# Layer 3's last sweep by seven half-width products for each 2x2 square of adjacency tiles

## The chip, the cores and the metric

One NeuronCore of a Trainium2 chip runs the kernel. The metric is device time in microseconds of one execution. TensorE (PE) multiplies; VectorE (DVE), ScalarE (ACT) and GpSimd (POOL) do elementwise work; SyncE (SP), ACT and POOL also issue DMAs.

## The reference, cut to what matters

Four graph layers run over 4096 nodes with 128 features and one adjacency `adj` (4096 x 4096, fp32, multiplied as a dense matrix). Each layer is normalised, passed through ReLU and added back. The change touches the fourth layer (index 3):

```python
a_hat = adj + eye(n)
d_inv_sqrt = rsqrt(sum(a_hat, axis=1))
out = (d_inv_sqrt[:, None] * a_hat * d_inv_sqrt[None, :]) @ (h @ weight) + bias
x = x + out                      # h = relu(layernorm(x)), n = 4096, 128 features
```

The kernel multiplies `a_hat` by the scaled `h` first and by `weight` afterwards. In all, five passes over the adjacency are needed: layer 0, layer 1 twice, layer 2 (on weights made from the adjacency), layer 3.

## The kernel before

The adjacency is cut into 8 x 8 tiles of 512 x 512. A tile is 1 MB, stored transposed, and lies in SBUF as 128 partitions x (4 blocks x 512). A *product* of tile (i, j) takes four matmuls (line 1310), one for each block of 128 nodes of panel j: the stationary operand is 128 nodes x 128 features, the moving one 128 nodes x 512 nodes of panel i, and the sum stands transposed in one PSUM bank (128 features x 512 nodes). Five passes make 320 products.

A *sweep* goes through tiles once and uses a tile for two layers where it can: the "main" product belongs to the layer that is being finished, the "chain" product of the same tile to the layer that comes next. Chain sums leave PSUM by ScalarE into `partial` (line 868), and the main sum is added to them when its row is done (`main_evacuate`, line 1163). In the sweep of layer 2 the chain products are those of layer 3 below the diagonal (j < i), but for tile (7, 6). The last sweep does what is left of layer 3, row by row: the 36 tiles on and above the diagonal and tile (7, 6), in all 37 products. On a diagonal tile VectorE first adds the identity (`add_ones`, line 1236), two products ahead (`ONES_AHEAD`).

A row that is complete goes from PSUM to `sums_t`, one product later through the dense matmuls with `weight` (line 1325, four blocks), then VectorE adds `bias3` to x (line 1220), scales, adds x (line 1227) and ACT issues the store. The last row does this in two halves (lines 1156, 1158, 1317, 1203, 1211).

The order of all of it is written by `Planner`: `sweeps()` lists the tiles, `product` emits a product, `run_due` emits the steps of rows that are due, `radial_steps` places layer 2's elementwise work and `add_ones`, and `tile_loads` gives each tile one of 9 slots (3 more lie in `weights`, used in the first sweeps only) and puts its load behind the last use of the tile that held the slot. Each engine then goes through the same list of steps in order and waits on semaphores. SP issues every tile load (line 775); POOL has nothing to do in the last sweep.

```python
    l2 = [(i, j, True, j < i and (i, j) != LAST_BUT_ONE) for i, j in turn]
    l3 = [(i, j, True, False) for i in up for j in range(i, NP)]
    l3[-1:-1] = [(*LAST_BUT_ONE, True, False)]
```

Of the kernel before, what the change touches and what calls it, by code (L numbers as in the profile page):

```python
# [27 lines left out]
P = 128  # L28
N = 4096
PANEL = 512  # L30
NP = N // PANEL
# [6 lines left out]
ONES_AHEAD = 2  # L38
# [20 lines left out]
LAST_BUT_ONE = (NP - 1, NP - 2)  # L59
# [47 lines left out]
def sweeps():  # L107

    up = range(NP)
    fresh_last = lambda i, rest: [*range(i - 1), *rest, *range(max(i - 1, 0), i)]  # L110
    rows = [(i, j, False, j <= i or early_layer0(i, j)) for i in up
            for j in ([0] if i == 1 else []) + fresh_last(i, range(NP - 1, i, -1))[:7 if i != 1 else 6] + [i]]
    parted = [t for t in rows if t[0] in PARTED and t[1] == 0]
    rows = [t for t in rows if t not in parted]
    rows[NP:NP] = parted
    l0 = [(i, j, True, False) for i in up for j in range(i + 1, NP) if not early_layer0(i, j)]

    l1a = [(i, j, True, False) for j in up for i in (0, 1)] + [(1, 0, False, True)]
# [5 lines left out]
    l2 = [(i, j, True, j < i and (i, j) != LAST_BUT_ONE) for i, j in turn]  # L124
    l3 = [(i, j, True, False) for i in up for j in range(i, NP)]
    l3[-1:-1] = [(*LAST_BUT_ONE, True, False)]
    return [(None, L0, rows), (L0, None, l0), (L1A, L1B, l1a), (L1B, L2, l1b), (L2, L3, l2), (L3, None, l3)]
# [27 lines left out]
class Planner:  # L155
    def __init__(self):
        self.steps, self.visits = [], []
        self.tick = 0
        self.count = dict.fromkeys(["product", "main", "chain", "spill", "small", "norm", "first_norms", "result", "biased"], 0)
# [7 lines left out]
        self.size = {}  # L167

# [17 lines left out]
    def stage(self, panel):  # L186
# [3 lines left out]
        if what == "dense":  # L190
# [3 lines left out]
            self.readers["ev"][panel.ev] = s.e  # L194
# [13 lines left out]
        elif what == "untranspose":  # L208
            if layer == "batch_norm" and i == 0:
                panel.e_first = self.small("untranspose_first", layer=layer, i=i, ev=panel.ev).e  # L210
            panel.e = self.small("untranspose", layer=layer, i=i, ev=panel.ev, ready=panel.ready).e
            self.readers["ev"][panel.ev] = panel.e
        elif what == "bn_apply":
            ev = self.take("ev")
            panel.ev, panel.ready = ev["ev"], ("bn_applied", i + 1)
            self.emit("bn_apply", i=i, **ev)
        elif what == "norm":
            s = self.emit("norm", layer=layer, i=i, norm=self.count["norm"], rows=None, e=None)
            self.count["norm"] += 1
# [11 lines left out]
            made_by = ("norm", s.norm)  # L231
        elif what == "scale":
# [110 lines left out]
    def product(self, v, layer, i, j, kind):  # L343
        self.need(layer, j)
        key = (kind, layer, i)
        if key not in self.groups:
# [8 lines left out]
            free = [b for b in free if b not in taken]  # L355
            bank = min(free, key=lambda b: (b[0] != kind, self.bank_used.get(b, 0)))
# [4 lines left out]
        if (layer, i, j) == (L3, NP - 1, NP - 1):  # L361
            self.emit("result_bias", i=i)
# [25 lines left out]
        elif layer == L0:  # L388
            self.emit("layer0_evacuate", i=i, bank=g.bank, k=k, chain_count=self.made["partial", layer, i])
        else:  # L390
# [3 lines left out]
            self.begin(layer, i, self.tick, ready=("main", n), **ev)  # L394

    def radial_steps(self):
# [55 lines left out]
        for n, s in enumerate(s for s in products if s.layer == L3 and s.i == s.j):  # L452
            s.ones = n + 1
            place(s.k - ONES_AHEAD, -1, Step("add_ones", visit=s.visit, i=s.i, j=s.j))

        steps, due = [], []
        for s in self.steps:
            if s.kind == "product":
                steps += due
                due = [step for _, step in sorted(at.get(s.k, []), key=lambda t: t[0])]  # L460
# [3 lines left out]
    def tile_loads(self):  # L464

        first, last = {}, {}
        for v in self.visits:
            v.k = v.radial = v.added = v.parted = 0
        for t, s in enumerate(self.steps):
            uses_tile = s.kind in ("row_add", "row_part", "radial_seed", "radial_newton", "radial_mask", "add_ones") or s.kind == "product" and s.layer != L2  # L470
# [16 lines left out]
        loads, at = {}, -1  # L487
        in_slot, turns = [None] * (TILE_SLOTS + S_SLOTS), [0] * (TILE_SLOTS + S_SLOTS)
        for v, visit in enumerate(self.visits):
            if v not in first:  # L490

                continue

            slots = range(TILE_SLOTS + (S_SLOTS if v < self.first_visits else v < self.layer0_visits))
# [16 lines left out]
    def run(self):  # L511
# [9 lines left out]
        for n, (main, chain, tiles) in enumerate(all_sweeps):  # L521
# [12 lines left out]
            self.run_due()  # L534
            for i, j, m, ch in tiles:
# [16 lines left out]
        while self.open or self.late:  # L552
            self.tick += 1
            self.run_due()
        self.radial_steps()
# [4 lines left out]
def graph_layers_kernel(nc, x_in, adj_in, w0, b0, gamma, beta, w1, b1, w2, b2, mu, sigma, w3, b3, out):  # L560
# [3 lines left out]
    steps, visits = Planner().run()  # L564

    with ExitStack() as ctx:
# [64 lines left out]

        def by_block(ap):
# [53 lines left out]
        stored = [sem("stored_0"), sem("stored_1")]  # L686
        stored_last = sem("stored_last")
# [62 lines left out]
        def _(sp):  # L750
# [5 lines left out]
            for s in steps:  # L756
                if s.kind == "load":
                    v = visits[s.visit]
                    if v.before is not None:
# [6 lines left out]
                        if old.parted:  # L766
                            sp.wait_ge(parts_made, old.parted)
                        if old.radial:
# [17 lines left out]
        def _(pool):  # L786
# [8 lines left out]
            for s in steps:  # L795
# [47 lines left out]
        def _(act):  # L843
# [15 lines left out]
            for s in steps:  # L859
# [18 lines left out]
                elif s.kind == "degrees":  # L878
# [6 lines left out]
                    for n in range(B * s.i, B * s.i + B):  # L885
                        nc.scalar.activation(operand_of[L0][:, n, :], support0[:, n, :], ACT.Copy, scale=d0[:, n:n + 1])\  # L886
                            .then_inc(operand0_ready, 1)
                elif s.kind == "degree_rows":
# [97 lines left out]
        def _(dve):  # L986
# [65 lines left out]
            for s in steps:  # L1052
# [78 lines left out]
                elif s.kind == "batch_norm":  # L1131
# [16 lines left out]
                    nc.vector.tensor_copy(bias3[:, :], small[s.bank][:, 0:P]).then_inc(small_taken[s.bank], 1)  # L1148
                elif s.kind == "main_evacuate":
# [51 lines left out]
                elif s.kind == "result_bias":  # L1201
                    xs = x[:, blocks, :]
                    then(nc.vector.tensor_tensor(xs, xs, bias3[:, :].unsqueeze(1).broadcast_to([P, B, P]), ALU.add))
                elif s.kind == "dense" and ends_by_halves(s.layer, s.i):

                    dve.wait_ge(stored[s.result % 2], 16 * (s.result // 2))
# [8 lines left out]
                elif s.kind == "dense" and s.layer == L3:  # L1215

                    xs = x[:, blocks, :]
                    if s.result == 0:
                        wait_taken(dve, s.bias3)
                    then(nc.vector.tensor_tensor(xs, xs, bias3[:, :].unsqueeze(1).broadcast_to([P, B, P]), ALU.add))  # L1220
# [34 lines left out]
        def _(pe):  # L1255
# [10 lines left out]
            def wait_sums(ready):  # L1266

                what, n = ready
                if what == "main":
                    pe.wait_ge(main_taken, n + 1)  # L1270
                else:
# [4 lines left out]
            for s in steps:  # L1276
# [3 lines left out]
                if s.kind == "product":  # L1280
# [17 lines left out]
                    if s.first and evacuations:  # L1298

                        pe.wait_ge({"main": main_taken, "chain": chain_taken, "spill": spill_taken}[group], evacuations)  # L1300
                    bank = banks[s.bank]
                    for b in range(B):
# [5 lines left out]
                        elif by_half and b == HALF:  # L1308
                            wait_operand(s.operand)
                        last = nc.tensor.matmul(bank[:, :], operand_of[s.layer][:, B * s.j + b, :], moving[:, b, :],  # L1310
                                                start=s.first and b == 0, stop=s.last and b == B - 1)
                    last.then_inc(products_done, 1)
# [8 lines left out]
                elif s.kind == "dense":  # L1321

                    wait_sums(s.ready)
                    for b in range(HALF if s.e_first is not None else 0, B):
                        last = nc.tensor.matmul(small[s.bank][:, b * P:b * P + P],  # L1325
                                                sums_t[:, s.ev % 2, b * P:b * P + P],
# [80 lines left out]
```

## Time and profile before

| | |
|---|---|
| median of 3 runs | 1231.91 us (1230.74, 1231.91, 3241.09) |
| profiled execution, its own time | 1230.79 us |
| its span, first to last instruction | 1229.1 us |
| PE busy | 1173.7 us, 95% |
| VectorE busy | 749.0 us, 61% |
| ScalarE busy | 627.2 us, 51% |
| GpSimd busy | 100.6 us, 8% |
| mean granted TensorE clock | 0.985 of full speed |

One of the three runs, 3241.09 us, lies far from the two others. "Busy" is the union of an engine's instructions; a matmul's record covers its way through the array, so records overlap and the distance from start to start is what a matmul costs. Each fp32 matmul of the source stands as two records, each with its own weight load (PEld).

### The profile page before, as it was taken

Reading aid. Unit: us, or ns where it says so; the run is one execution under the profiler, and the core shown is the slowest. Engines: PE = TensorE matmul, PEld = TensorE weight load, DVE = VectorE, ACT = ScalarE, POOL = GpSimd, SP = SyncE. Lnnn points to the kernel's source line nnn. Section 1 sums busy time; section 2 is a strip of 40 time slices with the busy share of each in tenths; the row PEclk is TensorE's granted clock in tenths of the full one; section 3 lists DMA queues with packets and bytes.
Section 4 is the critical chain, followed back from the end, with each engine's and each line's share of the span. In section 5 each row is a group of like instructions: output and inputs, shape, how many; then the busy total and the mean of one; then the engine's idle time right before and its main releaser. Section 6 shows DMA issues by size and latency. Waiting matters only on the chain.

```text
span 1229.1 us, 8800 instructions
## 1 busy us (share of the span) xinstructions
PE 1173.7 (95%) x3077; PEld 549.3 (45%) x3077; DVE 749.0 (61%) x831; ACT 627.2 (51%) x483; POOL 100.6 (8%) x77
## 2 busy tenths in 40 slices
PE   1879999998999999999999999999999999999998
PEld 1434544444444444444445444444444444444444
DVE  6899981125866666667655777787466767731113
ACT  2222210003968888778758677988238486710000
POOL 2132200011400000000010000000111000000000
PEclk8889999998999999999999999999999999999999
DMA  9999987974697796578798454555765665658871
GB/s 360 420 420 421 420 349 261 372 273 170 228 407 293 288 358 272 208 276 330 282 386 347 153 184 158 171 210 198 287 256 214 267 231 202 223 207 309 304 273 34
DMA packets 52288, 338.69 MB, mean 276 GB/s; under 512 B 5749, under 2 KB 10774, under 8 KB 12054
## 3 DMA queue, kind: packets, MB, share of 16 engines
q1 hardware_dynamic: 42336, 303.06, 65.3%
q10 hardware_dynamic: 9910, 35.08, 7.1%
q8 instruction: 25, 0.41, 0.1%
q14 instruction: 17, 0.14, 0.0%
HBM read 305.60 MB, written 32.52 MB: 275 GB/s over the span
## 4 chain that ended last, share of the span: by engine, by line
PE 85%; DVE 6%; ACT 3%; DMA 3%; issue 2%; POOL 0%; SPq 0%; DVEq 0%; ACTq 0%
PE main L1310 52%; PE chain L1310 29%; DMA tiles<-in_adj_dram 2%; PE small L1325 2%; DVE weights L1243 1%; DVE recips L1245 1%; ACT recips L965 1%; DVE recips L1065 1%; DVE weights L1250 1%; DMA weights<-in_adj_dram 1%; PE small L1352 1%; ACT recips L966 1%; PE main L1360 1%; ACT operand_a L916 0%; PE small L1344 0%
## 5 line engine op out<-in xcount | busy, mean ns | idle before, releaser
L1310 PE MATMUL main<-tiles,operand_b 128*128 128x512 f32 x792 | 350.4, 596 | 1.6 <-ACT operand_b L886 1.6
L1310 PE MATMUL chain<-tiles,operand_b 128*128 128x512 f32 x640 | 289.4, 599 | 2.0 <-ACT operand_b L886 2.0
L1310 PEld LDWEIGHTS main<-tiles,operand_b 128*128 128x128 f32 x792 | 149.5, 192 | 180.4 <-issue 179.9
L1310 PE MATMUL main<-tiles,operand_a 128*128 128x512 f32 x512 | 227.3, 596 | 0.6 <-ACT operand_a L909 0.6
L1243 DVE TENSOR_TENSOR weights<-tiles,recips 128x2048 f32<-128x2048 f32 x64 | 147.1, 2298 | 90.7 <-ACT recips L966 74.0
L1250 DVE SCALAR_TENSOR_TENSOR weights<-tiles,recips 128x2048 f32<-128x2048 f32 x64 | 148.1, 2314 | 73.8 <-ACT recips L975 73.8
L1310 PEld LDWEIGHTS chain<-tiles,operand_b 128*128 128x128 f32 x640 | 122.5, 192 | 153.8 <-issue 152.0
L974 ACT ACTIVATE recips<-recips,radial 128x2048 f32<-128x2048 f32 x64 | 127.9, 1999 | 81.2 <-DVE recips L1245 75.8
L1310 PEld LDWEIGHTS main<-tiles,operand_a 128*128 128x128 f32 x512 | 97.1, 192 | 118.4 <-issue 118.4
L1245 DVE SCALAR_TENSOR_TENSOR recips<-weights,recips 128x2048 f32<-128x2048 f32 x64 | 146.7, 2292 | 2.2
L965 ACT ACTIVATE recips<-tiles,tiny 128x2048 f32<-128x2048 f32 x64 | 127.6, 1993 | 34.3 <-DVE weights L1250 33.4
L975 ACT ACTIVATE recips<-recips,radial 128x2048 f32<-128x2048 f32 x64 | 128.2, 2003 | 2.1
L1310 PE MATMUL main<-weights,operand_a 128*128 128x512 f32 x288 | 128.4, 592 | 0.8 <-issue 0.8
L966 ACT ACTIVATE recips<-recips 128x2048 f32<-128x2048 f32 x64 | 122.3, 1910 | 2.0
L1310 PE MATMUL chain<-weights,operand_a 128*128 128x512 f32 x224 | 100.5, 593 | 1.9 <-DVE weights L1250 1.9
L814 POOL TENSOR_TENSOR ln_rstd<-ln_var,minus_half 128x4 f32<-128x4 f32 x31 | 54.1, 1746 | 380.7 <-DVE ln_var L1034 353.9
L1310 PEld LDWEIGHTS main<-weights,operand_a 128*128 128x128 f32 x288 | 54.1, 190 | 66.0 <-issue 66.0
L1163 DVE TENSOR_TENSOR sums_t<-main,partial 128x512 f32<-128x512 f32 x20 | 13.8, 689 | 87.4 <-PE main L1310 87.4
L1310 PEld LDWEIGHTS chain<-weights,operand_a 128*128 128x128 f32 x224 | 42.2, 190 | 54.0 <-issue 51.2
L1065 DVE TENSOR_TENSOR recips<-recips,tiles 128x2048 f32<-128x2048 f32 x26 | 59.6, 2294 | 3.1 <-DMA tiles<-in_adj_dram 1.7
L868 ACT ACTIVATE partial<-chain 128x512 f32<-128x512 f32 x27 | 15.9, 587 | 73.3 <-PE chain L1310 73.3
L838 POOL TENSOR_SCALAR_AFFINE_SELECT weights<-weights 128x2048 f32<-128x2048 f32 x8 | 15.4, 1920 | 376.8 <-DVE weights L1250 376.8
(127 smaller groups left out, 606.3 us busy)
## 6 DMA issues: line engine op xcount, KB each, us to landing
tiles<-in_adj_dram SPq DMA_DIRECT2D x238, 1024.0 KB, 6.7
kept_weights<-weights ACTq DMA_DIRECT2D x29, 1024.0 KB, 7.3
weights<-kept_weights SPq DMA_DIRECT2D x29, 1024.0 KB, 4.8
weights<-in_adj_dram SPq DMA_DIRECT2D x17, 1024.0 KB, 12.6
x<-in_x_dram SPq DMA_DIRECT2D x4, 512.0 KB, 14.5
tiles<-in_adj_dram SPq DMA_DIRECT2D x4, 512.0 KB, 19.9
weights<-degrees ACTq DMA_DIRECT2D x1, 2048.0 KB, 10.1
out_dram<-scratch ACTq DMA_DIRECT2D x7, 256.0 KB, 3.6
```

The costliest lines, as they stand in the source:

```text
L814: nc.gpsimd.tensor_tensor(ln_rstd[:, h, :], ln_var[:, h, :], minus_half[:, 0:B], ALU.pow)\
L868: nc.scalar.activation(partial[:, s.i, :], banks[s.bank][:, :], ACT.Copy)\
L965: then(nc.scalar.activation(y, tile_of(s.visit), ACT.Ln, bias=tiny[:, 0:1]))
L966: nc.scalar.activation(y, y, ACT.Exp, scale=-1.0).then_inc(recip_seeded, 1)
L974: then(nc.scalar.activation(y, y, ACT.Square, bias=radial[:, 2:3]))
L975: nc.scalar.activation(y, y, ACT.Exp, scale=radial[:, 4:5]).then_inc(exp_done, 1)
L1065: nc.vector.tensor_tensor(acc, acc, tile, ALU.add).then_inc(rows_added, 1)
L1243: then(nc.vector.tensor_tensor(t, tile_of(s.visit), y, ALU.mult))
L1245: nc.vector.scalar_tensor_tensor(out=flat(y), in0=flat(t), scalar=2.0, in1=flat(y), op0=ALU.subtract, op1=ALU.mult).then_inc(recip_done, 1)
L1250: nc.vector.scalar_tensor_tensor(out=weights[:, s.n % S_SLOTS, :, :], in0=tile_of(s.visit), scalar=CUTOFF, in1=recips[:, s.m % Y_SLOTS, :, ...
L1310: last = nc.tensor.matmul(bank[:, :], operand_of[s.layer][:, B * s.j + b, :], moving[:, b, :], start=s.first and b == 0, stop=s.last and b ...
L1325: last = nc.tensor.matmul(small[s.bank][:, b * P:b * P + P], sums_t[:, s.ev % 2, b * P:b * P + P], w_sb[:, 3 if s.layer == L3 else 1, :], ...
```

## The change

The last sweep is reordered and six groups of 2 x 2 tiles, called *squares* (rows 2i, 2i+1 and columns 2j, 2j+1 for (i, j) = (0,0), (0,1), (0,2), (0,3), (1,2), (1,3)), are multiplied by a seven-product scheme. A square has four tiles a, c / b, d and two operand panels, each split into two halves of 64 features, so it is a 2 x 2 matrix of tiles by a 2 x 2 matrix of half panels. Seven products of sums of tiles with sums of half panels stand in for eight. Two such half-width products form a *pair*: one writes PSUM partitions 0 to 63 ("top"), the other 64 to 127 ("bottom"), and their matmuls alternate block by block. Pairs 1, 2 and 3 belong to one square; pair 4 joins the seventh products of two squares. So six squares have 21 pairs of 8 matmuls (64 columns each).

Around them:

- VectorE makes five sums of half panels for each of four panel pairs (`half_forms`, 128 x 256 each), sums of tiles in place (`tile_form`, 128 x 2048 each: four for the diagonal square, three for each other), and brings four banks of square sums together in five `combine` steps for each of the two rows of squares; ScalarE copies halves between partitions for it.
- In the five squares off the diagonal the sum c + d is made by a DMA from GpSimd that adds tile d from DRAM onto tile c in SBUF.
- 14 tiles stay plain products, in the order of `PLAIN`, some between the pairs. Tile (1, 0) now belongs to a square and is dropped from the chain products of layer 2's sweep.
- The slots in `weights` serve tiles in the last sweep too (12 slots); `add_ones` comes three products ahead; x + bias3 moves to the `norm` step of layer 2 (`result_bias`).

```diff
-ONES_AHEAD = 2
+ONES_AHEAD = 3
-LAST_BUT_ONE = (NP - 1, NP - 2)
+IN_THE_LAST_SWEEP = ((NP - 1, NP - 2), (1, 0))
+SQUARES = ((0, 0), (0, 1), (0, 2), (0, 3), (1, 2), (1, 3))
+PLAIN = [(2, 2), (2, 3), (3, 3), (4, 5), (4, 4), (4, 6), (4, 7), (5, 6), (5, 5), (5, 7), (6, 6), (6, 7), (7, 6), (7, 7)]
...
+        def first(n):
+            q = squares[n]
+            half_forms(q.j)
...
+            q.k = {1: pair(1, q.first, q.last, [("top", "d", q, "-a2-b2"), ("bottom", "a", q, "b1-b2")],
+                           [q.tiles["a"], q.tiles["d"]], 0, q)}
+            if q.i == q.j:
+                form(q, "a", "c")
+                form(q, "c", "d")
+            else:
+                s = self.emit("tile_accumulate", i=q.i, j=q.j)
...
+                form(q, "a", "c")
+            if n + 2 < len(squares):
+                half_forms(squares[n + 2].j)
+            if q.last:
+                combine(q, 1)
+            self.run_due()
+        def third_form(n):
+            form(squares[n], "d", "a")
...
+        def second(n):
+            q = squares[n]
+            q.k[2] = pair(2, q.first, q.last, [("top", "c", q, "a2-a1"), ("bottom", "b", q, "a1+b1")],
+                          [q.tiles["c"], q.tiles["b"]], q.forms.get("c", 0), q)
+            form(q, "b", whole(q))
...
+        turn = iter(PLAIN)
+        half_forms(0)
+        plain(*next(turn))
+        half_forms(1)
+        plain(*next(turn))
+        plain(*next(turn))
+        first(0)
+        third_form(0)
+        open_sum = None
+        for n in range(len(squares)):
+            if n + 1 < len(squares):
+                first(n + 1)
+            if open_sum is not None:
+                combine(open_sum, 5)
+                open_sum = None
+            if n % 2 == 0 and n and fourth(n - 1):
+                open_sum = squares[n - 1]
+            plain(*next(turn))
+            second(n)
+            third(n)
+        plain(*next(turn))
+        fourth(n)
+        plain(*next(turn))
+        combine(squares[n], 5)
+        for i, j in turn:
+            plain(i, j)
...
+                elif s.kind == "tile_accumulate":
+
+                    wait_loaded(pool, s.tiles[0])
+                    if s.n:
+                        pool.wait_ge(tiles_accumulated, 16 * s.n)
+                    pool.dma_start(tile_of(s.tiles[0]), adj_in[2 * s.i + 1, 2 * s.j + 1, :, :, :], accum_op=ALU.add)\
+                        .then_inc(tiles_accumulated, 16)
...
+                elif s.kind == "tile_form":
+                    dve.wait_ge(products_done, s.after + 1)
...
+                    if s.summed is not None:
+                        dve.wait_ge(tiles_accumulated, 16 * s.summed + 16)
...
+                        nc.vector.tensor_tensor(tile_of(s.to), tile_of(s.to), tile_of(s.of), ALU.add)\
+                            .then_inc(tiles_formed, 1)
...
+                elif s.kind == "pair":
+                    pe.wait_ge(half_forms_made, s.halves)
...
+                    bank = banks[s.bank]
+                    for b in range(B):
+                        for half, tile, q, name in s.parts:
+                            last = nc.tensor.matmul(bank[TOP if half == "top" else BOTTOM, :], half_form(q.j, name)[:, b, :],
+                                                    tile_of(q.tiles[tile])[:, b, :],
+                                                    start=s.first and b == 0, stop=s.last and b == B - 1)
+                    last.then_inc(products_done, 1)
```

## Rows read from the trace of the kernel before

**Rows 1.** The page: busy time by engine, and the chain that ended last.

```profile
PE 1173.7 (95%) x3077; PEld 549.3 (45%) x3077; DVE 749.0 (61%) x831; ACT 627.2 (51%) x483; POOL 100.6 (8%) x77
PE 85%; DVE 6%; ACT 3%; DMA 3%; issue 2%; POOL 0%; SPq 0%; DVEq 0%; ACTq 0%
```

**Rows 2.** Busy time in stretches (columns: PE, PEld, DVE, ACT, POOL, clock, DMA share, GB/s).

```profile
1000.00:1060.00 60.00, 60.00 (x144) 26.80 (x143) 43.18 (x43) 43.16 (x23) 4.68 (x3) 1.00 0.63 232
1100.00:1140.00 40.00, 40.00 (x100) 18.18 (x99) 3.22 (x10) 0.00 (x0) 0.00 (x0) 1.00 0.88 309
1140.00:1180.00 40.00, 40.00 (x106) 18.70 (x105) 6.44 (x20) 0.00 (x0) 0.00 (x0) 1.00 0.89 307
```

**Rows 3.** Groups by line in the window from 1085 us (busy, mean ns, idle before).

```profile
L1310 PE MATMUL main<-tiles,operand_b 128*128 128x512 f32 x296 | 128.5, 592 | 0.0
L1310 PEld LDWEIGHTS main<-tiles,operand_b 128*128 128x128 f32 x296 | 55.6, 190 | 67.0 <-issue 67.0
L1163 DVE TENSOR_TENSOR sums_t<-main,partial 128x512 f32<-128x512 f32 x6 | 4.2, 692 | 61.0 <-PE main L1310 61.0
```

**Rows 4.** The chain that ended last, in order of time (start, us, what).

```profile
1121.71 0.89 PE small L1325 x8
1122.60 24.04 PE main L1310 x56
1146.64 0.89 PE small L1325 x8
1147.53 20.60 PE main L1310 x48
```

**Rows 5.** Timeline about the one matmul with 32 output partitions.

```profile
206.62 3.17 PE L1310 MATMUL main<-tiles,operand_b 128*128 128x512 f32 x7
209.19 0.10 PEld L1367 LDWEIGHTS small<-ident,d 128*32 128x32 f32 x1 [0.24 <-issue]
209.62 0.27 PE L1367 MATMUL small<-ident,d 128*32 128x128 f32 x1
209.62 0.30 PEld L1310 LDWEIGHTS chain<-tiles,operand_b 128*128 128x128 f32 x2 [0.33 <-issue]
209.73 2.74 PE L1310 MATMUL chain<-tiles,operand_b 128*128 128x512 f32 x6
```

**Rows 6.** The page's costliest groups: whole-tile additions of VectorE, ScalarE's evacuation.

```profile
L1065 DVE TENSOR_TENSOR recips<-recips,tiles 128x2048 f32<-128x2048 f32 x26 | 59.6, 2294 | 3.1 <-DMA tiles<-in_adj_dram 1.7
L868 ACT ACTIVATE partial<-chain 128x512 f32<-128x512 f32 x27 | 15.9, 587 | 73.3 <-PE chain L1310 73.3
```

**Rows 7.** Groups by line from 1085 us: small work of VectorE.

```profile
L1156 DVE TENSOR_TENSOR sums_t<-main,partial 128x256 f32<-128x256 f32 x1 | 0.4, 425 | 1.7 <-issue 1.7
L1220 DVE TENSOR_TENSOR x<-x,bias 128x512 f32<-128x512 f32 x7 | 4.8, 682 | 0.0
```

**Rows 8.** Tile loads by line 775: from 1100 us, then from 300 to 700 us.

```profile
L775 SPq DMA_DIRECT2D tiles<-in_adj_dram x26: 327/328/328, 1101.1 to 1190.5; - x26
DMA to landing us min/median/max: 4.6/5.5/7.5
...
L775 SPq DMA_DIRECT2D tiles<-in_adj_dram x76: 327/328/796, 310.0 to 694.3; - x76
DMA to landing us min/median/max: 4.7/7.8/17.1
```

**Rows 9.** Timeline of the end.

```profile
1223.51 0.59 PE L1310 MATMUL main<-tiles,operand_b 128*128 128x512 f32 x1
1224.19 0.42 DVE L1156 TENSOR_TENSOR sums_t<-main,partial 128x256 f32<-128x256 f32 x1 [1.71 <-issue]
1224.76 0.68 PE L1317 MATMUL small<-w_sb,sums_t 128*128 128x128 f32 x4 [0.67 <-DVE sums_t L1156]
1225.55 1.13 DVE L1211 SCALAR_TENSOR_TENSOR scratch<-small,d,x 128x128 f32<-128x128 f32 x4 [0.61 <-PE small L1317]
```

More of the change, by code:

```diff
@@ L158, in __init__ @@
         self.tick = 0
-        self.count = dict.fromkeys(["product", "main", "chain", "spill", "small", "norm", "first_norms", "result", "biased"], 0)
+        self.count = dict.fromkeys(["product", "main", "chain", "spill", "small", "norm", "first_norms", "result", "biased", "form", "combined", "accumulated"], 0)
         self.readers = {"ev": [], "rows": [], "ht": []}
@@ L167, in __init__ @@
         self.size = {}
+        self.added = {}
     def emit(self, kind, **fields):
@@ L355, in product @@
             free = [b for b in free if b not in taken]
+            if (kind, layer) == ("main", L3):
+                free = [self.plain_bank[i]]
             bank = min(free, key=lambda b: (b[0] != kind, self.bank_used.get(b, 0)))
@@ L451, in radial_steps @@
                 freed.append((s.k, ("used", s.k + 1)))
-        for n, s in enumerate(s for s in products if s.layer == L3 and s.i == s.j):
-            s.ones = n + 1
-            place(s.k - ONES_AHEAD, -1, Step("add_ones", visit=s.visit, i=s.i, j=s.j))
+        n = 0
+        for s in self.steps:
+            if s.kind == "product" and s.layer == L3 and s.i == s.j:
+                diagonals = [(s.visit, s.i)]
+            elif s.kind == "pair" and s.part == 1 and s.i == s.j:
+                diagonals = [(s.square.tiles["a"], 2 * s.i), (s.square.tiles["d"], 2 * s.i + 1)]
+            else:
+                continue
+            for visit, i in diagonals:
+                n += 1
+                place(s.k - ONES_AHEAD, -1, Step("add_ones", visit=visit, i=i, j=i))
+            s.ones = n
+            if s.kind == "pair":
+                s.square.ones = n
         steps, due = [], []
         for s in self.steps:
-            if s.kind == "product":
+            if s.kind in ("product", "pair"):
                 steps += due
@@ L467, in tile_loads @@
         for v in self.visits:
-            v.k = v.radial = v.added = v.parted = 0
+            v.k = v.radial = v.added = v.parted = v.formed = 0
         for t, s in enumerate(self.steps):
+            if s.kind in ("pair", "tile_form", "tile_accumulate"):
+                for visit in s.tiles:
+                    v = self.visits[visit]
+                    if s.kind == "pair":
+                        v.k = s.k + 1
+                    elif s.kind == "tile_form":
+                        v.formed = s.f + 1
+                    first.setdefault(visit, t)
+                    last[visit] = t
+                continue
             uses_tile = s.kind in ("row_add", "row_part", "radial_seed", "radial_newton", "radial_mask", "add_ones") or s.kind == "product" and s.layer != L2
@@ L534, in run @@
             self.run_due()
+            if main == L3:
+                self.last_l2 = max(s.k for s in self.steps if s.kind == "product" and s.layer == L2)
+                self.last_sweep()
+                continue
             for i, j, m, ch in tiles:
@@ L686, in graph_layers_kernel @@
         stored = [sem("stored_0"), sem("stored_1")]
+        results_biased = sem("results_biased")
+        tiles_formed = sem("tiles_formed")
+        tiles_accumulated = sem("tiles_accumulated")
+        half_forms_made = sem("half_forms_made")
+        square_taken = [sem(f"square_taken_{n}") for n in range(4)]
+        squares_taken = {f"square {n + 1}": square_taken[n] for n in range(4)}
+        halves_copied = sem("halves_copied")
+        combined = sem("combined")
         stored_last = sem("stored_last")
@@ L1311, in _ @@
                                                 start=s.first and b == 0, stop=s.last and b == B - 1)
+                    last.then_inc(products_done, 1)
+                elif s.kind == "pair":
+                    pe.wait_ge(half_forms_made, s.halves)
+                    for made_by in s.operands:
+                        wait_operand(made_by)
+                    for visit in s.tiles:
+                        wait_loaded(pe, visit)
+                    if s.summed is not None:
+                        pe.wait_ge(tiles_accumulated, 16 * s.summed + 16)
+                    if s.forms:
+                        pe.wait_ge(tiles_formed, s.forms)
+                    elif s.square.ones:
+                        pe.wait_ge(ones_added, B * s.square.ones)
+                    group, evacuations = s.bank_free
+                    if s.first and evacuations:
+                        pe.wait_ge({"main": main_taken, "chain": chain_taken, **squares_taken}[group], evacuations)
+                    bank = banks[s.bank]
[4 more added lines that the diff above has]
+                                                    start=s.first and b == 0, stop=s.last and b == B - 1)
                     last.then_inc(products_done, 1)
```

252 lines of the change are left out of this document (236 added, 16 removed).

## The prediction

> **What bounds the kernel now.** I read the page's engine shares and its chain first [rows 1]: PE is busy 95% of the span and makes up 85% of the chain. Then the busy time by stretch [rows 2]: in the last two stretches of layer 3 PE is busy 40.00 of 40 us at the full clock (2.4 GHz), VectorE only 3.2 and 6.4 us, ScalarE not at all, and the DMA engines show a share of 0.88 and 0.89. Layer 2's sweep, which loses one chain product, is full on PE too (60.00 of 60). What the reader should see next is that a busy PE here is a really full one: the 296 product records of the last sweep have no idle time in front of them [rows 3], and the chain gives their pace [rows 4]: 24.04 us for 56 records and 20.60 us for 48, so 0.4292 us from start to start. A product is four matmuls in two records each, 8 x 0.4292 = 3.434 us, and 296 / 8 gives the 37 products. A record's weight load (190 ns) lies under the record before it. So time goes away only where array time goes away, and VectorE mostly waits for PE (61.0 us in front of six evacuations [rows 3]).
>
> **The change part by part.** I count PE's time in units of one product, 3.434 us.
>
> *Array work.* Before: 37 main products and one chain product of tile (1, 0), together 38. After: 14 plain products and 21 pairs (six squares by 3.5). A pair has 4 blocks x 2 halves = 8 matmuls, 16 records. If the top and the bottom half run beside each other, 16 records take the time of 8 and a pair is one product: 35, three fewer, -10.3 us. If they run one behind the other, a pair costs 6.87 us: 14 + 42 = 56, +61.8 us. The trace of before has no two matmuls on different output halves, so these are the two bounds, and they lie far apart. The nearest row is the one matmul with 32 output partitions [rows 5]: it starts exactly one pace after its predecessor (206.62 + 7 x 0.429 = 209.62), and the next full product follows 0.11 us later, the pace of the small matmuls at full width (0.89 / 8 [rows 4]). It shows that a narrow matmul is not slower and needs no pause around it, but nothing on running two at once. I take the side-by-side case: the two halves share neither columns of the array nor output partitions, and their order alternates, so each neighbour can run under the other.
>
> *Stagger.* A matmul is two records on the same columns, so they follow each other: top-1, top-2, bottom-1, bottom-2. If starts stay in order, bottom-1 starts with top-2, and bottom-2 with the next top-1. In the steady state two records always run, but the first top-1 of a run of pairs and the last bottom-2 run alone: one extra pace for each unbroken run. Writing out the order of the sweep (plain, plain, plain, pair; then pair, plain, pair, pair; and so on) gives runs of 2, 3, 4, 3, 4, 2, 2 and 1 pairs, one of them split by row 4's dense step: 9 runs, 9 x 0.43 = +3.9 us. The bounds are 0 (bottom-1 overtakes) and 3.9; I take 3.9, as nothing in the trace shows a matmul overtaking.
>
> *Switching between full and half width.* 9 runs have 18 edges. Rows 5 price an edge at 0. The dearest reading is that nothing overlaps there: the part of a record beyond its pace (0.592 - 0.429 = 0.163 us) and a weight load (0.190): 0.353 x 18 = 6.4 us. I take 0, because rows 5 are the nearest case, and keep 6.4 for the range. The Trainium skill (TensorEngine Tiling (Array Packing), Key Properties) says that changing the tiling mode drains TensorE. By that rule the edges would cost something; the one narrow matmul of this trace shows no drain.
>
> *VectorE.* Tile forms: 4 + 5 x 3 = 19 at 2.29 us [rows 6] = 43.6 us. Half forms: 4 x 5 = 20 at 0.425 [rows 7] = 8.5 us. Combines: ten operations of up to 0.69 us in each of two rows of squares, about 12 us. The bias additions (8 x 0.68 [rows 7]) move into layer 2's sweep, where VectorE has 43 of 60 us [rows 2] and the work falls beside a full PE: 0. In the last sweep of 35 x 3.43 = 120 us VectorE then has some 64 us of new work beside about 20 of old, all under PE. The tightest place is the first square: forms a and c, one set of half forms and form d, 2.3 + 2.3 + 2.1 + 2.3 = 9.0 us, start after pair 1 (end of unit 4) and are due for pair 3 three units, 10.3 us, later. It fits with 1.3 us to spare; late, it would cost its excess once. ScalarE's six copies (0.59 us [rows 6]) have an idle engine.
>
> *The adding DMA.* It stands in POOL's queue alone, waits for tile c and the addition before it, and takes five VectorE additions away (11.5 us of an engine that is not the bound, so 0 gained). Behind its wait stand form a, then whatever VectorE does next, and pair 2. From the order, c is free to be loaded between 5.7 and 11 units before it is needed (the shortest is the last square's, about 20 us from landing to its forms). Such a DMA is not in this trace; a plain load lands in 4.6 to 7.5 us here and up to 17.1 with another queue beside it [rows 8]. All of these fit in 20 us, so I take 0 for its own length.
>
> *Loads.* 38 tiles and 5 additions in the sweep instead of 37 tiles, in 120 us. With 12 slots, writing out who frees which slot shows four plain tiles, (4,4), (4,6), (4,7) and (5,6), loaded only two units (6.87 us) before use; all others have more. The median landing is 5.5 us in the quiet stretch and 7.8 in the one with two queues [rows 8]: 0 to 0.9 us late each, and up to 10 if one meets the 17.1 us case. Three of the four fall near an addition; I take +1.0 us in all, from 0 to 10.
>
> *The end.* Row 3's sum is complete late: its `begin` is put two units later, so its dense step comes behind the last product, ahead of row 7's. PE's 0.89 us lie under row 7's evacuation (from 1224.19, dense at 1224.76 [rows 9]), but VectorE now has row 3's scaling, 1.13 us as line 1211's, ahead of row 7's: +1.1 us; 0 to 2.5 with the larger store in front of the last one.
>
> Sum: -10.3 + 3.9 + 0 + 1.0 + 1.1 = -4.3 us. The profiled execution took 1230.79 us (span 1229.1), so it would take 1226.5; it lies 1.1 under the median of 1231.91, and on that the sum is 1227.6 us. The best end of this case is -10.3, 1221.6; the other, with half the edges' price and a late load, about 1233.
>
> **The rivals.**
>
> *Exposed weight loads (slower).* In every pair, top and bottom have their own weight load. In the stream of before a load starts exactly when the record before it starts (209.62 for both [rows 5]), never two ahead. If loads of the half arrays keep that rule, bottom-1's load cannot begin before top-2 has started, and top-1's not before bottom-2: two loads of w stand in the open in each block. w is between 0.10 us (32 columns [rows 5]) and 0.19 (128), I take 0.14: 21 x 4 x 2 x 0.14 = +23.5 us on top of the sum without stagger (-10.3 + 1.0 + 1.1 = -8.2), so +15, 1247 us (1240 to 1256). It decides as soon as w x 168 exceeds 8.2 us, at w = 0.05. For it: loads never ran two ahead. Against it: full-width matmuls give no reason to, with one spare set of weights for the whole array. The Trainium skill (TensorE: Matmul & The Clock Gate, Part 3) gives 2.38 times for three matmuls packed by columns, 79% of three; an estimate from that figure makes 21 pairs cost 26% more, about +19 us on the pairs. No run here shows it yet, and it would lie close to this rival.
>
> *The halves don't run side by side (the change doesn't do what it says).* Each half product takes full time: +61.8 + 2.1, 1296 us, 5% slower. For it: both halves stream their own fp32 tile from the same 128 partitions, twice the reading of a full product. Against it: nothing in the rows, and they share no output.
>
> *The edges drain.* All of the 6.4 us on top of the forecast: 1234 us. Against it stands rows 5.
>
> *Loads or VectorE late.* A DMA share of 0.89 [rows 2] is high, and additions read SBUF as well. Two loads at the 17.1 us case cost 10 us each less cover, some +12 over the forecast: 1240 us. Against it: loads are asked for once in 3.4 us, and the first sweep's rates are not needed here.
>
> **How the numbers follow.** Forecast case (1221.6 to 1231) 0.53; draining edges (1231 to 1236) 0.10; exposed weight loads 0.20; late loads 0.07; one half after the other 0.10. The likeliest gives 1227.6 us. From 1221 to 1248 lie the forecast, the edges, the late loads and a good half of the exposed loads, 0.81. About 2%, 24.6 us, is what a measurement of this kernel can tell from no change; nothing saves that much, so faster 0.01 (one per cent for what I have not thought of), slower the serial case and the top of the exposed loads, 0.13, the rest, 0.86, within 2%.
>
> **What the profile after would show.** In a run of pairs, 16 records should take about 3.43 us, with starts in twos (right), 4.0 to 4.9 us with weight loads between (first rival) or 6.9 us (second). At edges a gap between the last full record and the first half one would be the drain. No idle time of PE on DMA or on VectorE's forms beyond 1 to 2 us. VectorE should be busy some 64 us more; POOL shows five DMA issues. Row 3's scaling stands between the last product and row 7's. The prediction is wrong if pairs take more than 3.7 us each, or if four tiles wait more than 2 us in all.

## The result and the profile after

The changed kernel took 1239.52 us (median of 5, 1235.69 to 1241.08) beside 1230.74 us for the kernel before on the same chip: ratio 1.007, 95% interval [1.0049, 1.009]. It is 0.7% slower where I had forecast 0.3% faster. The profiled execution took 1235.69 us, span 1233.9; it was the fastest of the five, so it shows the least of the loss.

The busy times of the page:

```profile
PE 1167.5 (95%) x3221; PEld 536.7 (43%) x3221; DVE 810.0 (66%) x888; ACT 630.1 (51%) x488; POOL 110.7 (9%) x82
PE 80%; DVE 8%; DMA 6%; ACT 3%; issue 2%; POOL 0%; SPq 0%; DVEq 0%; ACTq 0%
```

PE is 6.2 us less busy than before [rows 1], and the chain has moved from PE (85% to 80%) to VectorE (6% to 8%) and DMA (3% to 6%). So array time was saved, and more than that was given back as waiting. The last sweep in stretches (PE, PEld, DVE, ACT, POOL, clock, DMA share, GB/s), where the kernel before had PE at 40.00 of 40 [rows 2]:

```profile
1090.00:1110.00 20.00, 20.00 (x70) 7.32 (x70) 17.49 (x36) 0.00 (x0) 3.27 (x3) 1.00 0.89 265
1110.00:1130.00 20.00, 16.57 (x62) 5.58 (x60) 10.10 (x13) 0.00 (x0) 0.00 (x0) 0.91 0.83 278
1130.00:1150.00 20.00, 16.72 (x70) 5.66 (x68) 8.07 (x5) 0.00 (x0) 0.87 (x1) 1.00 0.97 331
1150.00:1170.00 20.00, 17.73 (x78) 6.54 (x76) 10.09 (x6) 0.00 (x0) 0.88 (x1) 1.00 0.99 344
1170.00:1190.00 20.00, 17.96 (x80) 6.80 (x78) 13.69 (x24) 1.81 (x3) 0.87 (x1) 1.00 0.99 344
1190.00:1210.00 20.00, 20.00 (x82) 7.44 (x80) 12.51 (x18) 0.59 (x1) 0.00 (x0) 1.00 0.38 140
```

From 1110 to 1190 us TensorE stands still for 11.0 us, and from 1130 us the DMA engines are full (0.97 to 0.99). The chain that ended last names what it stood for (start, us, what):

```profile
1096.71 7.02 PE main L1673 x32
1103.73 3.63 PE main L1652 x8
1107.36 3.61 PE chain L1673 x16
1110.97 0.02 issue
1110.98 9.23 DMA tiles<-in_adj_dram
1120.22 1.02 issue
1121.24 5.37 PE main L1652 x8
1126.61 7.02 PE chain L1673 x32
...
1140.95 10.24 DMA weights<-in_adj_dram
1151.19 0.28 issue
1151.48 12.77 DMA weights<-in_adj_dram
1164.25 0.03 issue
...
1172.16 8.82 DMA tiles<-in_adj_dram
```

Lines 1652 and 1673 are the plain products and the pairs. The first row is the array work nearly in its ideal form: 32 records, two pairs, in 7.02 us (the kernel before would pay 6.87 for two products [rows 4]). Then the load of tile (4,4) is issued at 1110.98, when pair 2 of the first square frees its slot, and lands 9.23 us later; VectorE adds the identity in another 0.90 us. TensorE had run out of work at 1117.81 and starts the product at 1121.24, after a gap of 3.43 us. The product also takes 5.37 us instead of 3.6: the granted clock averages 0.62 from 1121 to 1124 us (0.91 over the stretch of 20 us), so part of it ran at 1.2 GHz after the gap. The other gaps are 3.28 us before (4,6), 2.27 us before row 4's dense step and 2.04 us before (5,6). The piece of 12.77 us is an adding DMA. It made the third gap, though no tile was late for TensorE: row 4's evacuation (line 1502) stood in VectorE's queue behind form a (line 1445), which had waited 8.77 us for the addition.

```profile
1164.37 2.29 DVE L1445 TENSOR_TENSOR weights<-weights 128x2048 f32<-128x2048 f32 x1 [8.77 <-DMA weights<-in_adj_dram]
1166.58 0.69 DVE L1502 TENSOR_TENSOR sums_t<-main,partial 128x512 f32<-128x512 f32 x1
```

Landing times of the loads of line 1021 from 1080 us (first line) and of the additions of line 1085 (second):

```profile
DMA to landing us min/median/max: 4.8/7.4/12.4
...
DMA to landing us min/median/max: 9.5/10.8/12.8
```

Plain loads took 5.5 us before [rows 8]. The additions' share of the DMA engines from 1100 to 1190 us (queue: packets, MB, share of 16 engines):

```profile
q1 hardware_dynamic: 3066, 22.37, 62.7%
q0 software_dynamic: 720, 5.24, 29.5%
```

That is 5.6% of the stretch for each MB added and 2.8% for each MB loaded: an added tile costs the engines as much as two loaded ones.

### The profile page after: what moved, and what is told of

Same layout as the page of the kernel before. It is cut to its first block, busy times and chain, and to the rows that moved or that the text cites. A ratio compares the mean times of both kernels' runs of the same rounds, so it can differ in the third digit from the quotient of the medians.

```text
span 1233.9 us, 9274 instructions
## 1 busy us (share of the span) xinstructions
PE 1167.5 (95%) x3221; PEld 536.7 (43%) x3221; DVE 810.0 (66%) x888; ACT 630.1 (51%) x488; POOL 110.7 (9%) x82
## 4 chain that ended last, share of the span: by engine, by line
PE 80%; DVE 8%; DMA 6%; ACT 3%; issue 2%; POOL 0%; SPq 0%; DVEq 0%; ACTq 0%
PE main L1652 45%; PE chain L1652 28%; DMA tiles<-in_adj_dram 3%; DMA weights<-in_adj_dram 3%; PE chain L1673 2%; DVE recips L1331 2%; PE small L1689 2%; PE main L1673 1%; DVE weights L1583 1%; DVE recips L1585 1%; ACT recips L1231 1%; DVE weights L1590 1%; PE small L1716 1%; ACT recips L1232 1%; PE main L1724 0%
## 5 line engine op out<-in xcount | busy, mean ns | idle before, releaser
L1652 PE MATMUL chain<-tiles,operand_b 128*128 128x512 f32 x632 | 286.3, 600 | 2.0 <-ACT operand_b L1139 2.0
L1652 PE MATMUL main<-tiles,operand_b 128*128 128x512 f32 x584 | 260.8, 597 | 10.4 <-DMA tiles<-in_adj_dram 5.3
L1652 PEld LDWEIGHTS main<-tiles,operand_b 128*128 128x128 f32 x584 | 109.6, 191 | 142.5 <-issue 130.0
## 6 DMA issues: line engine op xcount, KB each, us to landing
weights<-in_adj_dram SPq DMA_DIRECT2D x25, 1024.0 KB, 11.3
```

## The experiments

Each kernel starts from the changed one. The traces differ by up to 3.2 us before the last sweep: the four small records of line 1702 behind its first product (1093.64 in the kernel before) start between 1089.24 and 1092.40 us. So a difference of one or two microseconds is read from the *sweep* in the trace, from the start of these records to 0.43 us, one record, behind the start of the last product's last one. Each is one execution, and in the kernel before and the one with row 3 early the sweep holds one dense step (0.9 us) more:

| kernel | time, us | sweep in the trace, us |
|---|---|---|
| before | 1230.74 (1231.4 beside the last four) | 130.3 |
| changed | 1239.52 | 138.6 |
| all sums by VectorE | 1224.05 | 125.8 |
| plain tiles loaded early | 1237.56 | 139.4 |
| both of these | 1225.59 | 125.8 |
| DMAs copy instead of adding | 1228.06 | 132.7 (an execution of 1233.14) |
| form a late, and early loads | 1227.58 | 128.1 |
| form a late | 1232.45 | 133.0 |
| all sums by VectorE, row 3 early | 1225.20 | 126.7 |
| top half first | 1253.15 | 153.2 |

**All sums by VectorE, no adding DMA.**

```diff
-            if q.i == q.j:
+            if True:
                 form(q, "a", "c")
                 form(q, "c", "d")
...
-            return "d" if q.i == q.j else "a"
+            return "d"
```

> The changed kernel, but all six squares make c + d with VectorE as the diagonal one does; no adding DMA is left. VectorE has five additions of 2.29 us more (11.5 us in a sweep of 125 us). Theory A (the adding DMA takes the engines from tile loads that are asked for only two units ahead): the loads of (4,4), (4,6) and (5,6) land within 7 us, TensorE's gaps of 3.4, 3.3 and 2.0 us and the 2.3 us before row 4's dense step shrink below 1 us each, the slow product after the first gap (5.4 us instead of 3.4) goes too: 9 to 12 us less than the changed kernel, about 1226 to 1229 us. Theory B (two units ahead and one queue in order are too short by themselves): the three gaps stay at 2 to 3 us, only row 4's 2.3 us go: 1234 to 1237 us. Theory C (VectorE becomes late with five more additions): gaps of TensorE behind additions, no gain.

Measured: 1224.05 us (4 runs, 1222.98 to 1224.96), ratio to the kernel before 0.9947 [0.9932, 0.9962]; profiled execution 1223.40 us. Theory A, and more than it asked. The sweep is 12.8 us shorter. Nothing but a tenth of a microsecond is left of the gaps; loads land in 5.6 us at the median. The stretches at which the changed kernel lost most, VectorE busy 19.2 us of 20 in the first:

```profile
1110.00:1130.00 20.00, 19.90 (x84) 6.67 (x82) 19.20 (x17) 0.00 (x0) 0.00 (x0) 1.00 0.81 304
1130.00:1150.00 20.00, 20.00 (x85) 6.70 (x82) 10.38 (x8) 0.00 (x0) 0.00 (x0) 1.00 0.90 351
```

**Plain tiles loaded ahead of c and b, adding DMA kept.**

```diff
             q.tiles["d"] = visit(rows[1], columns[1])
+            if n:
+                loaded_ahead.append(visit(*PLAIN[n + 2]))
             q.tiles["c"] = visit(rows[0], columns[1])
             q.tiles["b"] = visit(rows[1], columns[0])
...
-            self.product(visit(i, j), L3, i, j, "main")
+            self.product(loaded_ahead.pop() if loaded_ahead else visit(i, j), L3, i, j, "main")
```

> The adding DMAs stay; only the order of loads changes: the plain tile that follows a square's first pair is loaded ahead of tiles c and b of that square, which are needed only seven units later. Theory A and B both say that the three gaps for plain tiles go (lead of 3 to 6 units instead of 2) and the 5.4 us product with them: 10 us less; what stays is row 4's 2.3 us behind VectorE's wait for an addition: 1228 to 1231 us. Theory D (total bandwidth of the sweep is short): the lateness moves to tiles c and b and their forms, and at most 3 us are won: 1236 us or more.

Measured: 1237.56 us (1236.24 to 1238.26), ratio 1.0056 [1.0041, 1.0071]. A miss for A and B: the gaps for plain tiles are gone, but the sweep is no shorter. D had the amount, and the place in part: it is a form that is late, but by an addition and not by a load. The wait has moved into VectorE's queue, as its timeline shows:

```profile
1146.37 2.29 DVE L1447 TENSOR_TENSOR tiles<-tiles,weights 128x2048 f32<-128x2048 f32 x1 [16.14 <-DMA weights<-in_adj_dram]
1148.58 0.68 DVE L1464 COPY recips<-main 128x512 f32<-128x512 f32 x1
1149.30 0.68 DVE L1468 TENSOR_SCALAR recips<-main 64x512 f32<-64x512 f32 x1
1150.13 1.08 PE L1675 MATMUL main<-tiles,operand_a 128*64 128x512 f32 x1 [3.49 <-DVE recips L1468]
...
1165.25 2.29 DVE L1447 TENSOR_TENSOR weights<-weights,tiles 128x2048 f32<-128x2048 f32 x1 [10.87 <-DMA tiles<-in_adj_dram]
1167.46 0.68 DVE L1504 TENSOR_TENSOR sums_t<-main,partial 128x512 f32<-128x512 f32 x1
1168.29 0.98 PE L1691 MATMUL small<-w_sb,sums_t 128*128 128x128 f32 x3 [5.72 <-DVE sums_t L1504]
```

Form a (line 1447) waits 16.1 and 10.9 us for an addition. Nobody needs the form so early, but behind it stand the combine that frees a bank and row 4's evacuation, and TensorE waits 3.5 and 5.7 us for those. After the gaps it ran in part at the lower level: the granted clock is 0.89 from 1145 to 1160 us and 0.77 from 1160 to 1175. From record start to record start gaps and lower clock cost 13.7 us, against 13.0 in the changed kernel. Counted from the records of line 1702, the second, third and fourth addition were issued 3.4, 1.1 and 0.3 us later than there, while TensorE, no longer held up by plain tiles, came to what stands behind them sooner.

**Both edits.** The two diffs above together.

> Both edits: sums by VectorE, plain tiles loaded ahead of c and b. If late loads and the wait for additions are all that was lost, TensorE has no gap over 0.5 us in the sweep, and the time is 1230.8 - 10.3 + 1.4 (nine edges of 0.15) + 1.1 (end) = 1223 us. If VectorE is late with 24 whole-tile additions, gaps behind it appear and it lies above the better of the other two.

Measured: 1225.59 us (1224.01 to 1226.63), ratio 0.9959 [0.9944, 0.9973]; one gap of 0.10 us. The sweep is the same as without the early loads, 125.8 us: where nothing is added by DMA, the order of loads is worth nothing. (The expectation's 0.15 us for an edge is less than half of what a run of pairs costs; see below.)

**GpSimd's DMAs copy instead of adding.** Tile d overwrites c, so the sum c + d is left out and the output is not layer 3's.

```diff
-                    pool.dma_start(tile_of(s.tiles[0]), adj_in[2 * s.i + 1, 2 * s.j + 1, :, :, :], accum_op=ALU.add)\
+                    pool.dma_start(tile_of(s.tiles[0]), adj_in[2 * s.i + 1, 2 * s.j + 1, :, :, :])\
```

> The five DMAs from GpSimd stay but only copy tile d over tile c; the sum c + d is left out, so the output is not layer 3's. It tells the price of adding from that of 5 MB more. If adding itself is dear (reading the destination too, twice the engine time per MB as the trace suggests: 29.5% of the engines for 5.2 MB against 62.7% for 22.4 MB), landings fall from 10.8 to 6 to 8 us and the gaps shrink by half or more: 1229 to 1234 us. If the 5 MB or the software queue are what costs, landings stay near 10 us and the time within 2 us of the changed kernel.

Measured: 1228.06 us (10 runs, 1226.92 to 1234.64; the profiled one 1233.14), ratio 0.9983 [0.997, 0.9997]. The five DMAs land after 7.9 us at the median instead of 10.8, TensorE's gaps sum to 5.2 us instead of 11.0, and their share shows the price of adding directly:

```profile
q0 software_dynamic: 720, 5.24, 15.3%
```

2.9% for each MB, the price of a load, and half of the 5.6% with the addition. So of the 15.5 us between the changed kernel and the one without these DMAs, some 11.5 hang on the adding itself. The other 4 hang on having the five DMAs at all, by five more tiles to move and by the wait for them in VectorE's queue, which stays; the two are not told apart.

**Form a moved behind the next pair 3, with the early loads, and alone.** The line taken out is that of the squares off the diagonal.

```diff
-                form(q, "a", "c")
...
         def third_form(n):
+            if squares[n].summed is not None:
+                form(squares[n], "a", "c")
             form(squares[n], "d", "a")
```

> The order of loads of the second experiment and the adding DMA, and form a (a + c, which waits for the addition) moved behind the next pair 3, directly ahead of form d. Theory H (what the second experiment still lost is VectorE standing at an addition with a combine and row 4's evacuation queued behind it): its gaps of 3.5 and 5.7 us go, and with loads early too TensorE waits less than 2 us in the sweep: 1224 to 1228 us. Theory D (bandwidth of the sweep is short whatever the order): gaps of 5 us or more remain, 1232 us or more.

Measured: 1227.58 us (5 runs, 1225.98 to 1228.51), ratio 0.9967 [0.9955, 0.9979]; gaps 0.44 and 1.54 us. Theory H. The additions are no faster (median landing 12.2 us), but nothing that is urgent stands behind them. The sweep is 2.3 us longer than without any additions. The larger gap stands behind one load of 16.9 us:

```profile
1148.89 16.92 DMA tiles<-in_adj_dram
1165.80 0.14 issue
1165.94 7.09 PE main L1676 x32
```

> The changed kernel with form a moved as in the run beside it, the loads in their old order. By theory H the 2.3 us before row 4's dense step go, but the gaps for the plain tiles (3.4, 3.3 and 2.0 us, and the slow product after the first) stay: 1233 to 1237 us. If all gaps hang on VectorE's wait (which also holds back additions of the identity and frees slots late), they go too: below 1230 us.

Measured: 1232.45 us median of 10 runs, in two groups: six of 1231.1 to 1232.5, four of 1241.4 to 1244.1; ratio 1.0044 [1.0016, 1.0072]. Six runs lie just below the 1233 to 1237 us of theory H, four well above. The profiled one (1232.34) has gaps of 3.06, 0.51, 1.33 and 0.50 us, all of them before plain tiles: the gap before row 4's dense step is gone, and loads still come late. But they cost less than theory H said (3.4, 3.3 and 2.0 us before), so VectorE's wait seems to have held back a part of them too: a load that needs a form done first waited 4.0 us for it in the changed kernel and 2.0 here. That this is the whole of it is not shown. What makes the slower group stays open; no other version fell into two groups so clearly (the copying one had 1233 and 1235 us beside 1227 to 1230).

**Row 3's dense step two products earlier, on the version without additions.**

```diff
-                p = self.begin(L3, 2 * i + h, self.tick + 2, ready=("combined", self.count["combined"]), ev=None)
+                p = self.begin(L3, 2 * i + h, self.tick + (2 if part == 3 else 0), ready=("combined", self.count["combined"]), ev=None)
```

> The first experiment (all sums by VectorE) with the dense step of the second row of each square row begun two products earlier, so that row 3's scaling no longer stands between the last product and row 7's. If that scaling costs what the trace shows at the end (last product's end to the last scaling 2.2 us instead of 1.6, and 0.3 more to the end of the span), it takes 0.6 to 1.1 us off 1223.4 to 1224.1: 1223 us. If the store ahead of the last one costs nothing and PE sees the dense step elsewhere: no difference.

Measured: 1225.20 us (1223.21 to 1227.01), ratio 0.9948 [0.9935, 0.9961]: no gain over the first experiment, as the second theory said. In the traces the last evacuation is followed by the last row's scaling after 1.39 us (1217.31 to 1218.70) instead of 1.99 (1215.59 to 1217.58), and from the end of the last product to the end of the span it is 4.9 us instead of 5.9. But row 3's dense step, 0.89 us of TensorE, now stands among the products again, and the sweep is 0.9 us longer (126.7 against 125.8). The two cancel.

**Pairs with all of the top half first.**

```diff
-                    for b in range(B):
-                        for half, tile, q, name in s.parts:
+                    for half, tile, q, name in s.parts:
+                        for b in range(B):
```

> The changed kernel with the two loops of a pair exchanged: four matmuls to the top half, then four to the bottom half, instead of alternating block by block. Theory F (TensorE starts a matmul of the other half only when it is next in order, within a look-ahead of a few instructions): the halves run one after the other but for the seam, a pair of 3.43 us takes 6.5 to 6.9, and the time rises by 60 to 72 us to 1300 us or so. Theory G (TensorE keeps a long queue per half and lets bottom matmuls pass waiting top ones): pairs stay at 3.4 to 3.5 us and the time stays near the changed kernel's, 1236 to 1241 us.

Measured: 1253.15 us, one run. Neither theory. The first run of two pairs in the timeline:

```profile
1098.80 2.36 PE L1673 MATMUL main<-tiles,operand_a 128*64 128x512 f32 x5
1100.57 0.64 PE L1673 MATMUL main<-tiles,rows_t 128*64 128x512 f32 x1
1100.99 0.59 PE L1673 MATMUL main<-tiles,operand_a 128*64 128x512 f32 x1
1101.05 0.59 PE L1673 MATMUL main<-tiles,rows_t 128*64 128x512 f32 x1
```

And the chain that ended last:

```profile
1098.87 8.90 PE main L1673 x32
1107.76 3.63 PE main L1652 x8
```

The first bottom record starts 1.77 us behind the first top record, four paces, while three top records of the same pair (operand_a) are still to come. From there on both halves run together, and at the end of the run the bottom ones run alone: 8.90 us for two pairs instead of 7.02. With nine runs that is about 9 x 1.88 = 16.9 us. The time rose by 17.5 (1253.15 against 1235.69), but that they agree is in part luck: the sweep is only 14.6 us longer, as its gaps sum to 6.6 us instead of 11.0 while one more product ran at the lower clock (5.33 us, 1.7 more), and 2.2 us were lost before the sweep. So matmuls of the other half do pass waiting ones, but here the first of them started only together with the fifth of the eight ahead of it.

## Why the prediction was wrong

**Array work (-10.3 us): right.** Halves run side by side, 21 pairs at the price of 21 products; in every run of pairs of the trace the pace is 0.43 us for two records.

**Stagger (+3.9 us) and switching (0): near in sum, by luck.** The order that I wrote out was right, the assumption that no record starts ahead of its turn was not:

```profile
1095.69 1.02 PE L1652 MATMUL main<-tiles,operand_b 128*128 128x512 f32 x2
1096.64 0.64 PE L1673 MATMUL main<-tiles,operand_a 128*64 128x512 f32 x1
1096.65 0.64 PE L1673 MATMUL main<-tiles,rows_t 128*64 128x512 f32 x1
1097.12 0.59 PE L1673 MATMUL main<-tiles,operand_a 128*64 128x512 f32 x1
1097.13 0.59 PE L1673 MATMUL main<-tiles,rows_t 128*64 128x512 f32 x1
...
1103.66 3.70 PE L1652 MATMUL main<-weights,operand_b 128*128 128x512 f32 x8
1107.29 1.08 PE L1673 MATMUL chain<-tiles,operand_a 128*64 128x512 f32 x4
```

Top-1 and bottom-1 start 10 ns apart: no stagger. But the edges, which I priced at nothing from the one narrow matmul of [rows 5], do cost. The two pairs take 7.02 us from their first start (1096.64) to the next product's (1103.66) instead of 6.87, and that product, full width between two runs, takes 3.63 us to the next start instead of 3.43. That is 0.35 us for a run, 0.17 for an edge; added up over the record starts of the whole sweep it is 3.1 us, half of the 6.4 that I had kept as the dearest case. The Trainium skill (TensorEngine Tiling (Array Packing), Key Properties) says that a change of the tiling mode drains TensorE. This trace agrees in that every change of width costs time; what the 0.17 us consist of it doesn't show. The Trainium skill (TensorE: Matmul & The Clock Gate, Part 3) has three packed matmuls at 79% of three. Two in a steady stream lose less here: with the edges of a run of two pairs 6.87 / 7.22, 95%.

**The adding DMA (0) and loads (+1.0 us): the steps that failed.** Together they cost 13.0 us, counted from record start to record start: four gaps (11.0 us of idle time, 11.3 between starts) and 1.7 for the product at the lower clock. The sign of being wrong that I had set, four tiles late by more than 2 us in all, came with 8.8 us for three of them. Two errors lie in these terms. First, I priced an addition as one more load, and it takes the engines for two: the sweep carries 38 tiles and five additions, 48 loads' worth, and the engines are 97 to 99% busy from 1130 to 1190 us. The four tiles that I had named as loaded two products (6.87 us) ahead had no room for that; three of them waited. I had the place and the bound (up to 10 us) and chose 1.0 from the quiet landings. Second, I judged the addition by when its result is needed (some 20 us) instead of by what stands behind its wait in VectorE's queue. I wrote "then whatever VectorE does next", and did not put a time on it; it was combines and row 4's evacuation. The second experiment shows that wait by itself, 9.2 us of gaps with loads in time, and moving form a together with the early loads removes it.

**The end (+1.1 us): right in size, and half of the account.** From the end of the last product to the end of the span 5.9 us (1228.00 to 1233.9) instead of 5.0 (1224.10 [rows 9] to 1229.1): +0.9. But the dense step of row 3 that moved there no longer stands among the products: -0.9, which I left out. In all the move is worth nothing, as the version with row 3 early shows from the other side.

**VectorE (0): right.** Even five additions more hide under TensorE in the first experiment.

**The sum with measured terms.** One term is no part of the forecast: where the execution stood when the last sweep began. The first product of the sweep, before and after:

```profile
1090.21 3.60 PE L1310 MATMUL main<-tiles,operand_b 128*128 128x512 f32 x8
1085.81 3.60 PE L1652 MATMUL main<-tiles,operand_b 128*128 128x512 f32 x8
```

It came 4.4 us earlier. The chain product that was dropped is 3.4 of them, and 1.0 lies within what executions differ by up to there. So -10.3 + 3.1 + 13.0 + 0.9 - 0.9 - 1.0 = +4.8, and 1230.79 + 4.8 = 1235.6 beside 1235.69. The median is 3.8 us above this execution. The four others have no trace, so what they lost more is not shown. Without additions the sum is -10.3 + 3.1 + 0.2 (the gap that is left) + 0.9 - 0.9 - 0.6 = -7.6, 1223.2; measured 1223.40.

**The rivals.** Exposed weight loads fell. The loads of both halves (timeline of the weight loads) stand within 10 ns of each other, one pace apart from the next two, and take 0.14 us under the running matmuls:

```profile
1097.98 0.14 PEld L1673 LDWEIGHTS main<-tiles,operand_a 128*64 128x64 f32 x1 [0.28 <-issue]
1097.99 0.14 PEld L1673 LDWEIGHTS main<-tiles,rows_t 128*64 128x64 f32 x1
1098.41 0.14 PEld L1673 LDWEIGHTS main<-tiles,operand_a 128*64 128x64 f32 x1 [0.28 <-issue]
```

One half after the other fell, as 16 records take 3.43 us within a run. Draining edges came at half their price. Late loads had 0.07 and 1240 us; that is what happened, with the addition's double price and what stands behind its wait as the parts I had not seen.

The loss has two causes that cover for each other, which the runs show as a square, by time and by sweep in the trace: neither edit 1239.5 and 138.6, early loads alone 1237.6 and 139.4, late form alone 1232.5 and 133.0 (but 1242 in four runs of ten), both 1227.6 and 128.1. Early loads are worth nothing in the sweep alone and 4.9 us with the late form. And both together only work around the one cause: with no adding DMA it is 1224.1 us and 125.8, the fastest version measured, 0.5% below the kernel before.

## What to carry to other kernels

An operation that is moved from an engine with room to DMA is free only if the DMA engines have room for it in that stretch; read their share there, and count an addition as two transfers, as it measured here. For a wait put into an engine's queue, price not when its result is needed but what stands behind it. Where a loss has two causes, an edit that shows nothing alone can be worth much beside the other: try them as a square. And when work moves to another place, book it out where it left.

## What the runs showed of the hardware

- Two half-width fp32 matmul streams, each with its own tile from all 128 partitions, kept the pace of one full-width stream within a run: 0.43 us for a record of each. Going to half width and back cost 0.17 us an edge, 3.1 us for nine runs.
- TensorE started waiting matmuls of one half ahead of those of the other: 10 ns behind the first record when they stood two records back, but only after four paces (1.77 us) when eight stood ahead.
- Adding DMAs held the DMA engines 5.6% of a 90 us stretch for each MB, plain ones from the same queue 2.9%.
- After a gap of 3.43 us the granted clock fell (0.62 over the next 3 us, one product 5.37 us instead of 3.6); a gap of 3.28 us 20 us later left it at 1.00.
